# Key-bias shift on VectorE, affinities between the query halves, routing of two groups at once, 48 warm-up products

**Profile.** The page is one execution under the profiler, slowest core; times in us unless marked ns, Lnnn a source line. Parts: engine busy times, 40 slices in busy tenths (PEclk is TensorE's granted clock), DMA queues, the critical chain, the costliest instruction groups (busy, mean ns, idle before and its releaser), DMA issues.

```text
span 661.1 us, 14007 instructions
## 1 busy us (share of the span) xinstructions
PE 607.4 (92%) x4178; PEld 547.4 (83%) x4178; DVE 530.2 (80%) x1251; ACT 401.7 (61%) x824; POOL 297.7 (45%) x276
## 2 busy tenths in 40 slices
PE   4969899899999769999999999999999999999992
PEld 4656676677776648998998999999999999999992
DVE  3779999999989585677577139999999899999992
ACT  3688788887886545655431026666666666666660
POOL 3104042141231363377857115466566575665631
PEclk7989999999999789888896999999999999999996
DMA  9700000000000003355472714565655656665600
GB/s 297 213 2 1 0 2 0 0 0 0 1 0 1 1 16 97 112 171 167 161 247 94 288 64 135 188 202 194 204 189 178 217 187 210 180 214 166 227 14 1
DMA packets 43737, 76.69 MB, mean 116 GB/s; under 512 B 3280, under 2 KB 31185, under 8 KB 43573
## 3 DMA queue, kind: packets, MB, share of 16 engines
q1 hardware_dynamic: 40020, 66.66, 31.6%
q0 software_dynamic: 3408, 8.53, 3.5%
q10 hardware_dynamic: 272, 1.05, 0.4%
HBM read 66.62 MB, written 10.52 MB: 117 GB/s over the span
## 4 chain that ended last, share of the span: by engine, by line
PE 72%; DVE 10%; ACT 9%; issue 5%; POOL 1%; DMA 1%; ACTq 0%; DVEq 0%; POOLq 0%
PE bank L831 21%; PE bank L843 6%; PE bank L845 6%; PE bank L844 6%; PE bank L612 5%; PE bank L535 5%; PE bank L555 4%; DVE xc L1141 3%; PE bank L749 2%; PE bank L734 2%; PE bank L558 2%; ACT xnA L885 2%; ACT sp L916 2%; PE bank L743 2%; ACT sp L911 2%
## 5 line engine op out<-in xcount | busy, mean ns | idle before, releaser
L831 PE MATMUL bank<-arena,w 128*128 128x128 f32 x1248 | 145.8, 275 | 1.1 <-DVE arena L1461 1.1
L831 PEld LDWEIGHTS bank<-arena,w 128*128 128x128 f32 x1248 | 142.8, 192 | 1.5 <-issue 1.5
L1083 ACT ACTIVATE w_hi<-w_sb 128x1024 fp32r (+1 forms) x78 | 81.9, 1051 | 60.1 <-PE bank L845 60.1
L401 POOL TENSOR_TENSOR yv<-yv,gz 128x512 f32<-128x512 f32 x32 | 53.1, 1669 | 141.6 <-DVE yv L1166 141.6
L1481 DVE TENSOR_TENSOR w_lo<-w_sb,w_hi 128x1024 fp32r<-128x1024 f32 x78 | 98.0, 1258 | 3.4 <-ACT w_hi L1083 1.5
L843 PE MATMUL bank<-w_hi,hT_hi 128*128 128x256 f32 x312 | 92.0, 295 | 2.1 <-DVE arena L1488 2.1
L845 PE MATMUL bank<-w_hi,hT_lo 128*128 128x256 f32 x312 | 88.8, 285 | 0.0
L844 PE MATMUL bank<-w_lo,hT_hi 128*128 128x256 f32 x312 | 88.7, 284 | 0.0
L1071 ACT ACTIVATE arena<-bank,lane_sb 128x128 f32<-128x128 f32 x156 | 44.6, 369 | 59.1 <-PE bank L831 45.5
L494 POOL TENSOR_SCALAR x_flat<-x_flat 128x256 f32<-128x256 f32 x39 | 55.0, 1410 | 48.1 <-DMA x_flat<-expert_rows 31.1
L505 POOL DMA_INDIRECT layer_out<-arena,scatter_cols x39 | 39.6, 1016 | 81.0 <-DVE arena L1496 74.2
(11 more groups left out here) (176 smaller groups left out, 1251.7 us busy)
## 6 DMA issues: line engine op xcount, KB each, us to landing
w<-in_w_t SPq DMA_DIRECT2D x39, 1024.0 KB, 5.3
w_sb<-in_w_t SPq DMA_DIRECT2D x8, 1024.0 KB
x_flat<-expert_rows SPq DMA_DIRECT2D x39, 132.0 KB, 2.1
x_flat<-in_x SPq DMA_DIRECT2D x1, 3072.0 KB, 15.3
arena<-in_ctx_t SPq DMA_DIRECT2D x8, 256.0 KB, 2.9
arena<-in_ctx SPq DMA_DIRECT2D x8, 256.0 KB, 2.9
expert_rows<-arena SPq DMA_DIRECT2D x1, 1056.0 KB, 8.1
uu<-in_in_w_t ACTq DMA_DIRECT2D x1, 1024.0 KB, 6.5
```

The lines of the kernel that those rows point to most:

```text
L401: nc.gpsimd.tensor_tensor(yv[:, c, :], yv[:, c, :], gz[par][:, c, :], ALU.mult) \
L831: mm = matmul(bank[2 + 2 * par + half][:, f * P:(f + 1) * P], w1_now[k][:, d * F + at:d * F + at + P], xT_d[:, d, :], start=(d == 0), stop ...
L1083: act_(w2_hi[:, 4 * half:4 * half + 4, :], split(w2_sb[:, bass.ds(e * (KF * D) + half * 4 * D, 4 * D)], 4), ACT.Copy).then_inc(S["d_w2_hi" ...
```

**Timings so far.**

| what | value |
|---|---|
| time, median of three | 663.46 us |
| profiled execution, its own time | 662.92 us |
| its span | 661.1 us |
| TensorE busy | 607.4 us (92%) |
| VectorE busy | 530.2 us (80%) |
| ScalarE busy | 401.7 us (61%) |
| GpSimd busy | 297.7 us (45%) |

**Task.**

```python
x = x + attn(layernorm(x))                       # recurrence
q = layernorm(x) @ Wq + bq;  k = ctx @ Wk + bk;  v = ctx @ Wv + bv
x = x + softmax(q @ k.T) @ v                     # cross attention
aff = x @ centroids.T                            # [4096, 8]
e = argmax(aff); alpha = sigmoid(aff[e])
h = relu((xhat * ln_g[e] + ln_b[e]) @ w1[e].T + b1[e])
out = x + (alpha * (x + h @ w2[e].T + b2[e]) + (1 - alpha) * x)
```

**Change tried.** The shift is no longer a product with a projected bias column in "stage". A row `wq @ bk`, the same on all partitions, is made once, and VectorE multiplies each normalised tile by it and sums. The affinities of group i-1 are made in two halves, one behind each of the two products of q. Groups 0 to 5 are routed in pairs, 6 and 7 alone, and the rows of a pair are written in two successive steps. The warm-up has 48 products.

```diff
-        KEEP = 120
+        KEEP = 48
+        BATCHES = ((0, 1), (2, 3), (4, 5), (6,), (7,))
+        LAST_OF = {gs[-1]: n for n, gs in enumerate(BATCHES)}
...
+            READY_AT = {g: gs[-1] + 2 + k for gs in BATCHES for k, g in enumerate(gs)}
+            def step_b(i):                            # GpSimd
+                if i + 3 < G:
                     rstd_b(i + 3)
+                if i + 1 < G:
                     add_bv(i + 1)
-                if has_rows:
-                    rows_out(i - 2)
+                for g in range(G):
+                    if READY_AT[g] == i:
+                        rows_out(g)
                 rstd_2(i)
...
-            def q_part(n):
+            def q_part(n, m=None):
                 pe.wait_ge(S["b_xnT_ready"], KD * n + KD)
                 for k in range(KD):
                     mm = matmul(bank[4][:, :], wqk[:, k, :], xnTB[:, k, :], start=(k == 0), stop=(k == KD - 1))
-                mm.then_inc(S["b_q_done"], 1)
+                    if k == KD - 1:
+                        mm.then_inc(S["b_q_done"], 1)
+                    if m is not None:
+                        affinity(m, (2 * k, 2 * k + 1))
...
-            def stage(n, with_shift=True, with_aff=True):
-                if with_shift:
-                    pe.wait_ge(S["b_xnT_ready"], KD * n + KD)
-                    for j in range(GB):
-                        for k in range(KD):
-                            mm = matmul(bank[7][:, GB * E + j:GB * E + j + 1], xnTB[:, k, j * P:(j + 1) * P],
-                                        bk_proj[:, k:k + 1], start=(k == 0), stop=(k == KD - 1))
+            def affinity(m, tiles):
+                if tiles[0] == 0:
+                    pe.wait_ge(S["b_x2T_ready"], KD * m + KD)
+                for j in tiles:
+                    for k in range(KD):
+                        mm = matmul(bank[7][:, j * E:(j + 1) * E], xlTB[:, k, j * P:(j + 1) * P],
+                                    cent_c[:, k, :], start=(k == 0), stop=(k == KD - 1))
...
+            def key_bias_row():
+                for e in range(KD):
+                    mm = matmul(bank[6][:, 0:D], bk_sb[:, e:e + 1].broadcast_to([P, P]), wq_sb[:, e, :],
+                                start=(e == 0), stop=(e == KD - 1))
...
+            def prefix(n):
+                tiles = GB * len(BATCHES[n])
...
+                matmul(to, before[:, :], hot, start=True, stop=False)
+                for j in range(tiles):
+                    later = tiles - j
...
             def normalise(n):                         # ScalarE
                 act.wait_ge(S["b_nbias"], n + 1)
-                if not isinstance(n, int) or n > 0:
+                if n > 0:
                     act.wait_ge(S["b_transposed"], KD * n)
+                    act.wait_ge(S["b_shift"], GB * n)
...
+            def query_shift(n):                       # VectorE
+                dve.wait_ge(lns[1]["out"], GB * n + GB)
+                if n > 0:
+                    dve.wait_ge(S["b_neg"], n)
+                dve.nop(nofuse=True)
+                for j in range(GB):
+                    stt(shift_product[j], xnB[:, j, :], 1.0, bk_row, ALU.mult, ALU.mult, accum_out=shift[:, j:j + 1]) \
+                        .then_inc(S["b_shift"], 1)
...
+            def step_b(i):                            # VectorE
                 sums_rcp(i)
                 score_max(i + 1)
+                if i + 2 < G:
+                    query_shift(i + 2)
+                if i + 3 < G:
                     ln_stats(dve, 1, i + 3)
+                if i > 0:
                     row_columns(i - 1)
-                if has_rank:
-                    ranks(i - 2)
+                if i - 2 in LAST_OF:
+                    ranks(LAST_OF[i - 2])
                 add_attn(i)
+                if i + 3 < G:
                     scale_and_bias(i + 3)
                 dve.wait_ge(S["b_x2"], GB * i + GB)
                 ln_stats(dve, 2, i)
-                copy_stage(i + 2, with_shift=has_xn, with_aff=has_prev)
-                if has_prev:
+                if i > 0:
+                    copy_affinity(i - 1)
                     top_affinity(i - 1)
```

More of the change, by code:

```diff
@@ L178, in decoder_program @@
         slot_rows, xhat_d = split(Dm["rows"], RING), split(Dm["xhat"], 2)
-        Rm = take(B["tables"], [("hot", (GB + 1) * E), ("eq", GB * E), ("cand", GB * E), ("rank", GB * E),
-                                ("max", GB), ("first", GB), ("index", GB), ("ealpha", GB), ("pos", GB), ("cent", KD * E), ("csum", E),
+        BATCHES = ((0, 1), (2, 3), (4, 5), (6,), (7,))
+        LAST_OF = {gs[-1]: n for n, gs in enumerate(BATCHES)}
+        BT = 2 * GB
+        Rm = take(B["tables"], [("hot", (BT + 1) * E), ("eq", BT * E), ("cand", BT * E), ("rank", BT * E), ("aff", BT * E),
+                                ("max", BT), ("first", BT), ("index", BT), ("ealpha", BT), ("pos", BT), ("cent", KD * E), ("csum", E),
                                 ("ge", SP_ * (E - 1)), ("per_e", E * TILES)])
-        hot, eq, cand, rank = (split(Rm[n], k) for n, k in (("hot", GB + 1), ("eq", GB), ("cand", GB), ("rank", GB)))
+        bk_row = split(B["slot_hT"], 4)[:, 0, :]
+        shift_product = [split(B["slot_hT"], 4)[:, k, :] for k in (1, 2, 3)] + [B["slot_o"][:, 0:D]]
         cent_c = split(Rm["cent"], KD)
@@ L466, in rstd_2 @@
                 ln_rstd(pool, 2, i)
-            def step_b(i, has_next, has_stats, has_rows=True):
-                if has_stats:
+            READY_AT = {g: gs[-1] + 2 + k for gs in BATCHES for k, g in enumerate(gs)}
+            def step_b(i):
+                if i + 3 < G:
                     rstd_b(i + 3)
-                if has_next:
+                if i + 1 < G:
                     add_bv(i + 1)
-                if has_rows:
-                    rows_out(i - 2)
+                for g in range(G):
+                    if READY_AT[g] == i:
+                        rows_out(g)
                 rstd_2(i)
[L477 to L485, removed]
+            for i in range(G):
+                step_b(i)
+            for g in range(G):
+                if READY_AT[g] >= G:
+                    rows_out(g)
             def normal(s, k, turn):
@@ L626, in fold_wk @@
                            start=(e == 0), stop=(e == KD - 1))
-                for k in range(KD):
-                    for e in range(KD):
-                        matmul(bank[7][:, 2 * C + 2 + k:2 * C + 3 + k], wq_sb[:, e, k * P:(k + 1) * P],
-                               bk_sb[:, e:e + 1], start=(e == 0), stop=(e == KD - 1))
                 for e in range(KD):
@@ L713, in probs_t @@
                 pe.wait_ge(S["b_probs"], GB * i + GB)
-                if not isinstance(i, int) or i > 2:
-                    pe.wait_ge(S["r_ranked"], i - 2)
+                if i - 3 in LAST_OF:
+                    pe.wait_ge(S["r_ranked"], LAST_OF[i - 3] + 1)
                 for j in range(GB):
@@ L718, in probs_t, with g_part @@
                 mm.then_inc(S["b_prT_done"], 1)
-            def g_part(i, stages):
+            def g_part(i):
                 pe.wait_ge(S["b_prT_ready"], i + 1)
                 pe.wait_ge(S["ld_c"], 16 * i + 16)
-                pe.wait_ge(S["b_stage_copied"], stages)
+                if i > 1:
+                    pe.wait_ge(S["b_aff_copied"], i - 1)
                 for j in range(GB):
@@ L735, in v_part @@
                            B["wv"], start=True, stop=True).then_inc(S["b_v_done"], 1)
-            def stage(n, with_shift=True, with_aff=True):
-                if with_shift:
-                    pe.wait_ge(S["b_xnT_ready"], KD * n + KD)
-                    for j in range(GB):
-                        for k in range(KD):
-                            mm = matmul(bank[7][:, GB * E + j:GB * E + j + 1], xnTB[:, k, j * P:(j + 1) * P],
-                                        bk_proj[:, k:k + 1], start=(k == 0), stop=(k == KD - 1))
[L745 to L751, removed]
+            def affinity(m, tiles):
[5 more added lines that the diff above has]
+                                    cent_c[:, k, :], start=(k == 0), stop=(k == KD - 1))
+                if tiles[-1] == GB - 1:
+                    mm.then_inc(S["b_aff_done"], 1)
+            def key_bias_row():
+                for e in range(KD):
+                    mm = matmul(bank[6][:, 0:D], bk_sb[:, e:e + 1].broadcast_to([P, P]), wq_sb[:, e, :],
+                                start=(e == 0), stop=(e == KD - 1))
+                mm.then_inc(S["b_bk_row"], 1)
             pe.wait_ge(S["a_resid"], 2 * (G - 1))
+            key_bias_row()
             xn_t(0)
             q_part(0)
-            pe.wait_ge(S["a_u"], KI * G)
-            stage(0, with_aff=False)
             scores(0)
@@ L761, in _ @@
             q_part(1)
+            pe.wait_ge(S["a_u"], KI * G)
             out_proj(G - 1, 0)
             out_proj(G - 1, 1)
-            pe.wait_ge(S["b_stage_copied"], 1)
-            stage(1, with_aff=False)
             pe.wait_ge(S["a_resid"], 2 * G)
```

(204 more changed lines are left out.)

44 lines of the change are left out of this document (4 added, 40 removed).

**Effect.** The kernel now needs 1.6% less time.

The changed kernel took 654.48 us (median of four, 652.78 to 655.05), against 664.59 us for the kernel before in the same comparison: a ratio of 0.9842, 95% interval 0.9804 to 0.988. It is faster by about 10 us: clear of the noise, but less than 2%. The profiled execution took 655.05 us, the longest of the four, with a span of 653.3 us.

The account below looks back on a forecast made before the run. TensorE was taken to work without a gap in the attention phase, and its warm-up to hold back the experts: 663.5 - 2 (attention phase) - 12.2 (earlier start of the experts) = 649.3 us, range 643.5 to 655.

Parts of the forecast that it names:

- The warm-up: TensorE ahead of the experts: 48 products take 12 to 13 us, ending at about 368, in place of 29.16 us.
- the phase: Attention phase: a gain of 2 us counted for the whole of it.
- The first step: First step of the attention phase, where nothing was free: a loss of up to 2 us.
- The steps between: Attention steps after the first: about 2 us free for VectorE's added work, so gains only in steps without ranks.
- Steps with ranks: Attention steps that still have ranks: gain nothing.
- those without: Attention steps without ranks: gain 1 to 1.6 us.
- the four products of the shift: Key-bias work moved to VectorE as four 128x256 products: priced at 1.65 us.
- The tail and the late rows: GpSimd's row writes: four groups queue behind step 7; last write at about 367.2, first row at about 372.3.
- The idle wait: TensorE behind the shorter warm-up: waits some 4 us for the first expert row.
- the bad case: Idle wait halves TensorE's clock, VectorE chain lengthens every step by 1.65 us: about 667 us; slower given 0.02.
- the start of the experts: Start of the expert phase: moves from 384.5 to about 372, a gain of 12.2 us.

**Why the prediction was right in its answer, and where it missed.**

The forecast was 649.3 us with a range of 643.5 to 655; measured were 654.48 us. The main cause of the gain is the shorter warm-up, as forecast: with 48 products alone and nothing else changed the kernel took 646.9 us against 663.57, and with all the other changes and 120 products it took 664.15, no gain at all. The forecast missed 5 us: it had a gain of 14.2 us (2.1%), and some 10 came (1.6%), half a microsecond inside the slow end of the range. If a gain under 2% is counted as no change, this is the outcome to which the forecast gave a chance of 0.02; its 649.3 us lay close to that line itself. That the total stayed in the range is partly luck, as a loss of 9.7 us that was not forecast and 7.6 us of gain beyond the forecast nearly cancelled. The steps were these.

**The warm-up.** It was read from two facts of the trace before: the last of the products ended at 384.5 us, while the first expert row had been there since 367.0. Right: alone, the cut gave 16.7 us. In that run the row was there at 370.17 us and TensorE took it up at 371.33, so nearly the whole room was used, with no idle time.

**The start of the phase was not looked at: +9.7 us.** I counted from the first step on, and took the start as unchanged. But the shift of group 0 reads the normalised rows, and the normalising of group 1 overwrites them. On VectorE the shift stood behind the whole recurrence of the last group. Before the change nothing on VectorE read these rows, and while VectorE and GpSimd finished the recurrence, TensorE had already done the transposes and the q of group 1. Now ScalarE waited 10.33 us for the shift and TensorE 11.24 us for ScalarE. With the shift moved into the recurrence the wait fell to 1.56 us and the kernel took 646.56 us in place of 654.48. This is the largest single cost of the change. It does not cover all of the 9.7 us: with the shift moved the scores of group 1 still started 2.4 us later than before, after an output projection that took 10.02 us in place of 8.63.

**The first step.** A loss of up to 2 us was forecast, as the chain through VectorE, normalising and the copy of q had no room there; from the scores of group 1 to those of group 2 it took 2.7 us more. The size was about right, the mechanism only in part. TensorE had two new waits there. The one of 1.92 us for the copy of q is the forecast one. The other, 2.25 us for the normalised rows of group 2, is the wait of the start once more: ScalarE could not overwrite the rows until VectorE had read them for the shift, and waited 7.61 us, as that shift stood behind the addition of the last output projection. Moving the shift of group 0 alone left this wait at 2.25 us.

**The steps between were mis-sized: five steps gave 11.6 us, where I had about 4.** Steps with ranks, forecast to gain nothing, gained 1.9 and 2.4 us; those without, forecast at 1 to 1.6, gained 3.2 us twice and 0.9 us in the first. The chain through VectorE does set three of the five: there TensorE waits 0.39 to 0.91 us for the copy of q ahead of the scores, as in this row of TensorE's timeline after.

```profile
298.08 1.16 PE L710 MATMUL bank<-arena 128*128 128x128 f32 x8 [0.85 <-ACT arena L1012]
```

The new work was priced well: the four products of the shift were put at 1.65 us and took 1.47. What I overlooked is that TensorE lost its clock once in each of these five steps before. Timeline of TensorE before, then two of its stretches (the granted clock is the third number from the end):

```profile
286.88 2.29 PE L749 MATMUL bank<-arena 128*128 128x8 f32 x16
289.02 1.09 PE L717 MATMUL bank<-ident,arena 128*128 128x128 f32 x4
289.91 1.91 PE L708 MATMUL bank<-arena 128*128 128x128 f32 x8
...
295.37 1.89 PE L734 MATMUL bank<-arena 128*128 128x256 f32 x8
```
```profile
289.00:291.80 2.80, 2.80 (x15) 2.80 (x16) 1.38 (x8) 0.60 (x1) 2.47 (x3) 0.52 0.27 97
291.80:297.00 5.20, 5.20 (x43) 5.02 (x42) 4.78 (x23) 4.15 (x14) 2.26 (x4) 1.00 0.54 149
```

After the 16 narrow products of a step (8 of the key bias and 8 of the affinities, 32 records) the clock stood at half, and the transposes and scores behind them took 1.09 and 1.91 us. With the key-bias products gone and the affinities split between the halves of q, the same took 0.63 and 1.16, at a clock of 1.00. That is 1.2 us a step. As an estimate from these rows it is up to 6 of the 7.6 us by which the five steps beat my count; no run changed the clock alone, so this share is not shown. The faster scores and the missing prefix product also shortened the chain that I had taken as fixed: in a step without ranks the attention products started 3.76 us after the scores (287.69 to 291.45) in place of 5.46 (289.91 to 295.37). Timeline of TensorE after:

```profile
285.44 1.11 PE L700 MATMUL bank<-arena 128*128 128x512 f32 x2
286.38 0.95 PE L745 MATMUL bank<-arena 128*128 128x8 f32 x8
287.19 0.63 PE L719 MATMUL bank<-ident,arena 128*128 128x128 f32 x4
287.69 1.16 PE L710 MATMUL bank<-arena 128*128 128x128 f32 x8
...
291.45 1.89 PE L737 MATMUL bank<-arena 128*128 128x256 f32 x8
```

**The tail and the late rows.** That four groups in place of three would queue behind the last step was right: 12 writes in a row in place of 8, and the first expert row was normalised at 374.98 us. That is 8.0 us later than before. I had 3.3 (5.3 for the queue, though four writes were priced at 5.1, less 2 for a shorter phase); the phase ended later instead of earlier. Routing every group alone did not win the queue back: there were 8 writes again, and the kernel took 656.43 us, not less, at a granted clock of 0.50 to 0.67 from 340 to 370 us. With the shift of group 0 moved into the recurrence, single groups took 647.52 us and pairs 646.56; runs at an equal mean clock differ by less than 2 us, in either direction. What pairing is worth stays open within that.

**The idle wait.** TensorE was forecast to wait 4 us for the row and waited 3.2. That it would then run slower was named only as part of the bad case, and left out of the sum. The first hidden products took 5.33 us in place of 3.81, at a granted clock of 0.70; with 12 more warm-up products to fill the wait they took 3.81 again, at 1.00. The whole kernel then took 652.25 us, which its spread does not tell from 654.48. The Trainium skill, TensorE: Matmul & The Clock Gate, section "What's actually happening", says that the throttled clock is the default and activity releases it. By that rule the filled wait should bring full clock, and this trace agrees: 3.81 against 5.33 us. The steps before the change do not fit it as simply: TensorE was busy for 2.80 us of 2.80 at a granted clock of 0.52. There the measurement decides: records without a gap did not bring full clock.

In sum, in the traces: I had 2 us for the phase and 12.2 for the start of the experts, together 14.2. Measured were 7.8 between the two profiled executions, 662.92 and 655.05 us, and some 10 in the medians. The first row came 4.7 us later than I had it (the late start of 9.7 and a longer tail, in large part paid back by steps that gained more than I gave them), and 1.5 went to the clock.

**What to carry to other kernels.**

A filler that keeps an engine's clock up is a fixed length of time on the path: read from the trace when the data behind it is ready, and cut it to that, but not so far that an idle wait is left ahead of the data (here 3.18 us of waiting, then 1.5 us more for the next products). When an operation moves to another engine, look at what it reads and who overwrites it next, at the first round as well as in the steady state; the place in the new engine's queue decides when the buffer is free, and here that cost more than the operation. After a cut, check again where the filler ends, as delays that it used to hide are now paid: the rest of this change cost next to nothing behind 120 products and 7.6 us behind 48.

**What the runs showed of the hardware that I had not expected.**

TensorE can show no idle time and half clock together: before the change, 2.80 us of 2.80 busy at 0.52, directly after 16 products (32 records) of one and eight columns that took 4 us. The same trace has each kind alone: behind the key-bias products of 1.84 us the next transposes and scores took 0.63 and 1.06 us, and behind the affinities of 1.85 us the next transposes took 0.63 us, both at a granted clock of 1.00. In another execution of the same steps the half-clock stretch lay a little later (0.54 from 277.7 to 281.1 us). Whether taking narrow products away or splitting them up cured it was not tried apart.

The same code meets different clocks from one execution to the next. Before the change the last output projection took 8.63 us in one trace and 10.21 in another, with the same wait of 3.44 us ahead of it; the granted clock from 248 to 252 us was 1.00 and 0.74. Behind the long wait of the changed kernel and of its versions with the same start it took from 7.07 to 8.34 us in four traces. So a difference of 1 to 2 us in one stretch between single traces need not come from the edit.
